# Fourteen of sixteen attention results turned by VectorE and a DMA round trip instead of TensorE

## The diff under test

The transposes of maps 0 to 13 leave TensorE. VectorE transposes `pre` in squares of 32 x 32 into `squares`; the whole tile is written to a DRAM buffer `shuffle` by one DMA and read back by four into `shuffled`, which puts every square on the right partitions. ScalarE's ReLU of those maps reads `shuffled` instead of `turn_ps`. Maps 14 and 15 are turned by TensorE as before. GpSimd also takes over the third group of value scalings from VectorE. The input gets a fifth buffer, and the orders of all five engines inside a stage are laid out anew: TensorE puts one group of attention products behind each block of scores, and ScalarE's ReLU comes after the seventh exponential instead of the third. Lines of the diff that only declare semaphores are left out.

```diff
...
 EPS_LN = 1e-5
-XSLOTS = 4
+XSLOTS = 5
+SQ = 32
 BV, BT, GAMMA, BETA, MEAN, VAR = range(6)
-def attention_kernel(nc, x, adj, wq_rep, vectors, out):
+def attention_kernel(nc, x, adj, wq_rep, vectors, shuffle, out):
     B, C, N = x.shape
...
     LAST = B - 1
+    QUADS = P // SQ
+    RUN = N // QUADS
+    SHUFFLED = LAST - 1
     assert C == P and N == 2 * BANK and NB == 8 and REP <= P and B >= 4 and B % 2 == 0
...
         pre = sb("pre", [P, NB, C])
+        squares = sb("squares", [P, QUADS, NB, SQ])
+        shuffled = sb("shuffled", [P, 2, QUADS, NB, SQ])
         y_sb = sb("y_sb", [P, 2, N])
...
         def _(sp):
+            def load_next(b):
+                sp.wait_ge(resid_done, b + 1)
+                sp.dma_start(x_sb[:, b % XSLOTS, :], x[b + XSLOTS]).then_inc(x_loaded[b % XSLOTS], 16)
+            def save_squares(b):
+                sp.wait_ge(squares_done, b + 1)
+                if b >= 2:
+                    sp.wait_ge(shuffle_loaded[b % 2], 16 * QUADS * (b // 2))
+                sp.dma_start(shuffle[b % 2].rearrange("q b c n -> (q b) (c n)"),
+                             squares[:, :, :, :].rearrange("p c k a -> p (c k a)")).then_inc(squares_saved, 16)
+            def load_shuffled(b):
+                sp.wait_ge(squares_saved, 16 * (b + 1))
+                if b >= 2:
+                    sp.wait_ge(relu_done, b - 1)
+                for c in range(QUADS):
+                    sp.dma_start(shuffled[c * SQ:(c + 1) * SQ, b % 2, :, :, :].rearrange("p q k a -> p q (k a)"),
+                                 shuffle[b % 2, :, :, c, :].rearrange("q b n -> b q n")
+                                 ).then_inc(shuffle_loaded[b % 2], 16)
+            def store(b):
+                sp.wait_ge(norm_done, b + 1)
+                sp.dma_start(out[b], y_sb[:, b % 2, :]).then_inc(stored[b % 2], 16)
             sp.dma_start(x_sb[:, 0, HALVES[0]], x[0][:, HALVES[0]]).then_inc(first_half_loaded, 16)
...
             for b in range(LAST):
-                if b + XSLOTS < B:
-                    sp.wait_ge(resid_done, b + 1)
-                    sp.dma_start(x_sb[:, b % XSLOTS, :], x[b + XSLOTS]).then_inc(x_loaded[b % XSLOTS], 16)
-                sp.wait_ge(norm_done, b + 1)
-                sp.dma_start(out[b], y_sb[:, b % 2, :]).then_inc(stored[b % 2], 16)
+                if b < SHUFFLED:
+                    save_squares(b)
+                if b >= 1 and b - 1 + XSLOTS < B:
+                    load_next(b - 1)
+                if b < SHUFFLED:
+                    load_shuffled(b)
+                if b >= 1:
+                    store(b - 1)
+            store(LAST - 1)
             sp.wait_ge(last_norm, 1)
...
                 add_bias(s + 1, 0)
-                add_bias(s + 1, 1)
+                scale_values(s, 2)
                 if s + 2 < B:
                     split_x(s + 2)
-                add_residual(s - 1)
+                add_bias(s + 1, 1)
                 if s >= 2:
...
                 scale_values(s + 1, 0)
+                add_residual(s - 1)
                 scale_values(s + 1, 1)
+            scale_values(LAST, 2)
             root(LAST - 2)
...
                     act.wait_ge(stored[p], 16 * (b // 2))
-                act.wait_ge(turned, b + 1)
-                act.activation(y_sb[:, p, :], turn_ps[:, :], ACT.Relu, bias=bn_shift[:, 0:1]).then_inc(relu_done, 1)
+                if b < SHUFFLED:
+                    act.wait_ge(shuffle_loaded[p], 16 * QUADS * (b // 2 + 1))
+                    act.activation(y_sb[:, p, :].rearrange("p (k q a) -> p q k a", k=NB, q=QUADS),
+                                   shuffled[:, p, :, :, :], ACT.Relu, bias=bn_shift[:, 0:1]).then_inc(relu_done, 1)
+                else:
+                    act.wait_ge(turned, 1)
+                    act.activation(y_sb[:, p, :], turn_ps[:, :], ACT.Relu,
+                                   bias=bn_shift[:, 0:1]).then_inc(relu_done, 1)
             def last_relu_of(g):
...
             for s in range(1, LAST):
+                if s + 2 < B:
+                    round_x(s + 2)
                 copy_vt(s + 1, 0)
...
                         copy_vt(s + 1, 1)
-                        if s + 2 < B:
-                            round_x(s + 2)
-                    if k == 2:
-                        relu(s - 1)
                     if k == 3 and s + 2 < B:
                         round_q(s + 2)
+                    if k == 6:
+                        relu(s - 1)
             relu(LAST - 1)
...
                 dve.reciprocal(values[:, p, lo:hi, C:C + 1], row_sum[:, p, lo:hi]).then_inc(recip_done, 1)
-            def scale_last_values(b):
-                p = b % 2
-                lo, hi = RECIP_GROUPS[2]
-                dve.wait_ge(recip_done, NR * b)
-                dve.wait_ge(vt_biased, 2 * b + 2)
-                dve.tensor_tensor(values[:, p, lo:hi, 0:C], vt[:, p, lo:hi, 0:C],
-                                  values[:, p, lo:hi, C:C + 1].broadcast_to([P, hi - lo, C]),
-                                  ALU.mult).then_inc(scaled_dve, 1)
             def combine(b, g):
...
                 if g == 0 and b >= 1:
-                    dve.wait_ge(turned, b)
+                    if b <= SHUFFLED:
+                        dve.wait_ge(squares_done, b)
+                    else:
+                        dve.wait_ge(turned, 1)
                 for j in range(lo, hi):
...
                 step.then_inc(pre_done, 1)
+            def turn_squares(b):
+                dve.wait_ge(pre_done, NO * (b + 1))
+                if b >= 1:
+                    dve.wait_ge(squares_saved, 16 * b)
+                dve.transpose(squares[:, :, :, :].rearrange("p c k a -> p k c a"),
+                              pre[:, :, :].rearrange("p k (c b) -> p k c b", c=QUADS)).then_inc(squares_done, 1)
             def statistics(b):
...
                 combine(s - 1, 2)
+                turn_squares(s - 1)
                 for k in range(NB):
...
                         row_recip(s, 2)
-                        scale_last_values(s)
-                    if k == 1 and s >= 2:
+                    if k == 2 and s >= 2:
                         statistics(s - 2)
...
                             split_q(s + 2, 0)
-                    if k == 5:
-                        if s + 2 < B:
-                            split_q(s + 2, 1)
+                    if k == 5 and s + 2 < B:
+                        split_q(s + 2, 1)
+                    if k == 6:
                         combine(s, 1)
-                    if k == 6 and s >= 2:
-                        normalise(s - 2, slice(0, N), norm_done)
-                    if k == 7:
+                        if s >= 2:
+                            normalise(s - 2, slice(0, N), norm_done)
                         row_recip(s + 1, 1)
+            row_recip(LAST, 2)
             combine(LAST - 1, 2)
             statistics(LAST - 2)
-            row_recip(LAST, 2)
-            scale_last_values(LAST)
             aggregate(LAST - 2)
...
             def project(b):
-                if b >= 3:
-                    pe.wait_ge(relu_done, b - 2)
-                else:
-                    pe.wait_ge(vt_copied, 2 * b)
+                pe.wait_ge(vt_copied, 2 * b)
                 pe.wait_ge(x_lo_done, b)
...
                     if g == 0 and c == lo and i == RECIP_GROUPS[0][0]:
-                        pe.wait_ge(scaled_pool, 2 * b - 1)
+                        pe.wait_ge(scaled_pool, NR * (b - 1) + 1)
                     if g == 0 and c == lo and i == RECIP_GROUPS[1][0]:
-                        pe.wait_ge(scaled_pool, 2 * b)
+                        pe.wait_ge(scaled_pool, NR * (b - 1) + 2)
                     if g == 0 and c == lo and i == RECIP_GROUPS[2][0]:
-                        pe.wait_ge(scaled_dve, b)
+                        pe.wait_ge(scaled_pool, NR * b)
                     attend_block(b, i, c)
             def turn(b):
-                pe.wait_ge(vt_copied, 2 * min(b + 3, B))
+                pe.wait_ge(vt_copied, 2 * B)
                 pe.wait_ge(pre_done, NO * b + NO)
...
             for s in range(1, LAST):
-                attend(s, 0)
                 for k in range(NB):
                     scores(s + 1, k)
-                    if k == 0:
-                        values_and_adj(s + 1, 0)
-                    if k == 1:
-                        attend(s, 1)
-                        values_and_adj(s + 1, 1)
-                    if k == 3:
-                        attend(s, 2)
-                        turn(s - 1)
-                    if k == 4:
-                        attend(s, 3)
-                        if s + 2 < B:
-                            project(s + 2)
-                        attend(s, 4)
-                    if k == 5:
-                        attend(s, 5)
-                    if k == 6:
-                        attend(s, 6)
-                    if k == 7:
-                        attend(s, 7)
+                    if k == 4 and s + 2 < B:
+                        project(s + 2)
```

(10 more changed lines are left out.)

## The computation

```python
x, adj, wq = inputs        # (128, 128, 1024), (128, 128), (32, 128); wv = wt = adj
x_q = einsum('dc,bcn->bnd', wq, x)
x_k = einsum('dc,bcn->bdn', wq, x)
attn = softmax(einsum('bnd,bdm->bnm', x_q, x_k), axis=-1)      # 1024 x 1024 for each map
attn = attn / (1e-9 + attn.sum(axis=1, keepdims=True))
x_v = einsum('dc,bcn->bdn', adj, x) + bv[None, :, None]
x_r = einsum('bdn,bnm->bdm', x_v, attn)
t = einsum('dc,bcn->bdn', adj, x - x_r) + bt[None, :, None]
t = (t - bn_mean) * rsqrt(bn_var + 1e-5) * gamma + beta        # per channel
h = x + relu(t)
out = layernorm(x + h, axis=-1)                                # over the 1024 points
```

## Baseline

| what | value |
|---|---|
| time, median of 3 executions | 395.21 us (395.09 to 395.43) |
| span of the profiled execution, slowest core | 394.2 us (other cores from 391.2) |
| TensorE matmul busy | 381.0 us, 97% |
| VectorE busy | 290.6 us, 74% |
| ScalarE busy | 247.1 us, 63% |
| GpSimd busy | 150.8 us, 38% |
| chain that ended last, by engine | TensorE 94%, VectorE 2%, DMA 1% |
| granted TensorE clock, mean of the slowest core | 0.987 |
| DMA moved | 17.41 MB, mean 44 GB/s |

### Its profile

The page is one execution under the profiler, slowest core; times in us unless marked ns, Lnnn a source line. Parts: engine busy times, 40 slices in busy tenths (PEclk is TensorE's granted clock), DMA queues, the critical chain, the costliest instruction groups (busy, mean ns, idle before and its releaser), DMA issues.

```text
span 394.2 us, 8319 instructions; the slowest of 8 cores (391.2 to 394.2 us)
## 1 busy us (share of the span) xinstructions
PE 381.0 (97%) x2943; PEld 360.5 (91%) x2943; DVE 290.6 (74%) x554; ACT 247.1 (63%) x364; POOL 150.8 (38%) x126
## 2 busy tenths in 40 slices
PE   6899999999999999999999999999999999999992
PEld 5689899999999999999999999999999999999992
DVE  2676876859688695968869596886958688695845
ACT  4587776584858657484865748486575847656311
POOL 1244235170623517062361705336170532615141
PEclk9799999999999999999999999999999999999998
DMA  6100001002003030200303011030301103010112
GB/s 184 41 3 0 2 2 53 2 2 91 17 0 109 2 106 2 76 32 2 108 0 108 2 62 47 0 109 2 106 2 53 55 2 109 0 55 2 54 55 106
DMA packets 5367, 17.41 MB, mean 44 GB/s; under 512 B 848, under 2 KB 976, under 8 KB 5328
## 3 DMA queue, kind: packets, MB, share of 16 engines
q1 hardware_dynamic: 5184, 16.64, 12.2%
q10 hardware_dynamic: 144, 0.26, 0.2%
HBM read 8.51 MB, written 8.39 MB: 43 GB/s over the span
## 4 chain that ended last, share of the span: by engine, by line
PE 94%; DVE 2%; DMA 1%; issue 1%; ACT 1%; DVEq 0%; SPq 0%; POOLq 0%; ACTq 0%
PE att_ps L706 58%; PE score_ps L680 15%; PE turn_ps L695 4%; PE turn_ps L696 4%; PE turn_ps L697 4%; PE turn_ps L755 3%; PE turn_ps L649 2%; PE turn_ps L650 2%; PE turn_ps L648 2%; DMA x_sb<-x 1%; PE score_ps L669 1%; DVE neg_max L436 0%; DVE last_stats L529 0%; ACT probs L347 0%; DVE y_sb L514 0%
## 5 line engine op out<-in xcount | busy, mean ns | idle before, releaser
L706 PEld LDWEIGHTS att_ps<-values,probs 128*128 128x128 f32 x2048 | 245.5, 191 | 9.3
L706 PE MATMUL att_ps<-values,probs 128*128 128x129 f32 x2048 | 246.4, 275 | 0.0
L347 ACT ACTIVATE probs<-score_ps,neg_max 128x1024 f32<-128x1024 f32 x128 | 142.8, 1116 | 76.7 <-DVE neg_max L436 76.7
L436 DVE TENSOR_REDUCE neg_max<-score_ps 128x1 f32<-128x1024 f32 x128 | 154.9, 1220 | 23.6 <-PE score_ps L680 23.1
L680 PE MATMUL score_ps<-qb,qa 96*128 96x512 f32 x256 | 84.5, 420 | 0.9 <-ACT probs L347 0.4
L257 POOL TENSOR_TENSOR values<-vt,values 128x512 f32<-128x512 f32 (+1 forms) x30 | 25.0, 833 | 130.0 <-DVE values L465 130.0
L241 POOL TENSOR_TENSOR vt<-vt,value_bias 128x512 f32<-128x512 f32 x32 | 40.9, 1280 | 78.7 <-ACT vt L337 78.7
L680 PEld LDWEIGHTS score_ps<-qb,qa 96*128 96x128 f32 x256 | 40.4, 192 | 3.2 <-issue 1.6
L337 ACT COPY vt<-turn_ps 128x1024 f32<-128x1024 f32 x32 | 32.4, 1011 | 16.7 <-PE turn_ps L697 16.7
L490 DVE SCALAR_TENSOR_TENSOR pre<-att_ps,col_inv,vt 128x128 f32<-128x128 f32 x128 | 37.6, 346 | 6.3 <-DVE col_inv L484 2.8
L695 PE MATMUL turn_ps<-w_hi,x_hi 128*128 128x256 f32 x128 | 38.2, 298 | 1.7 <-DVE w_lo L449 1.5
(11 more groups left out here) (69 smaller groups left out, 258.1 us busy)
## 6 DMA issues: line engine op xcount, KB each, us to landing
x_sb<-x SPq DMA_DIRECT2D x15, 512.0 KB, 5.2
out<-y_sb SPq DMA_DIRECT2D x15, 512.0 KB, 2.9
x_sb<-x SPq DMA_DIRECT2D x2, 256.0 KB, 3.8
out<-y_sb SPq DMA_DIRECT2D x1, 256.0 KB, 2.1
out<-y_sb ACTq DMA_DIRECT2D x1, 256.0 KB, 2.3
adj_sb<-adj SPq DMA_DIRECT2D x1, 64.0 KB, 4.6
wq_sb<-wq_rep SPq DMA_DIRECT2D x1, 48.0 KB, 2.8
vec<-vectors SPq DMA_DIRECT2D x1, 3.0 KB, 4.7
```

Source lines behind the costliest of these rows:

```text
L347: act.activation(probs[:, p, k, :], score_ps[:, k % 2, :], ACT.Exp, bias=neg_max[:, p, k:k + 1], accum_out=row_sum[:, p, k:k + 1]).then_in ...
L436: dve.tensor_reduce(neg_max[:, b % 2, k:k + 1], score_ps[:, k % 2, :], AX.X, ALU.max, negate=True).then_inc(max_done, 1)
L706: done = pe.matmul(att_ps[:, (b * NO + g) % 2, at:at + VW], probs[:, b % 2, i, j * P:(j + 1) * P], values[:, b % 2, i, :], start=(i == 0 a ...
```

## A guess before measuring

TensorE was taken to bound the kernel, 94% of the chain of waits, 23.1 us a map. 395.2 - 12.2 (transposes removed) + 1 (last stage) = 384.0 us, range 382.3 to 389.5.

## Measured

Run time went down by 1.7%.

| | before | changed |
|---|---|---|
| time, median of 4 executions | 395.15 us | 388.18 us (387.69 to 388.69) |
| ratio to before, 95% interval | | 0.9828 [0.9813, 0.9844] |
| span of the profiled execution, slowest core | 394.2 us | 387.1 us |
| TensorE matmul busy | 381.0 us | 372.6 us |
| VectorE busy | 290.6 us | 301.2 us |

The account below looks back on a forecast made before the run.

Parts of the forecast that it names:

- the transposes lie on the path, 14 x 0.87 = 12.2 us: TensorE's chain of waits: taking eight transposes, 0.87 us a map, away from 14 maps removes 12.2 us from the path.
- if nothing else becomes the limit: Condition on the 12.2 us gain: no other engine or path limits the kernel at 22.2 us a map.
- in the steady stages the rest fits, and only the last stage adds 1 us: GpSimd's late residual and value scalings fit in steady stages; the last, without scores between attention products, adds 1 us.
- GpSimd's scalings of the values: Groups two and three, pushed by the 2.38 us residual into the next stage, close before use; expected to fit in steady stages.
- VectorE's transpose costs 0.8 to 1.2 us and the round trip about 8 us, both beside the path: VectorE's 128x1024 transpose takes 0.81 to 1.22 us; store and load take 2.9 + 5.2 = 8 us, somewhat more for short pieces.
- the slack: Round trip: squares ready some 3 us into the stage, ReLU waiting until its seventh exponential, some 17 us in.
- Strongest way to the other side: the transpose costs several times a plain pass: VectorE's float32 transpose costs say 5 us, needing 22.8 us a map and delaying row maxima: 404 us; slower given 0.07.

## Afterwards

### Why the forecast was right in direction and range, and too high in the gain

The forecast was 384.0 us with a range of 382.3 to 389.5; 388.18 us was measured, so the gain was 7.0 us where 11.2 had been expected. One term of the sum came in for a reason that the forecast did not give, and the other was mis-sized.

**The main cause of the measured outcome** is shown by four combinations of two things, the orders of work and the eight TensorE transposes of 14 maps:

| time, us | transposes on TensorE | taken off |
|---|---|---|
| old orders | 395.1 | 394.5 |
| new orders | 400.2 (stand-in transposes) | 388.2 |

Taking the transposes off is worth 12.0 us in the new orders (400.2 - 388.2; the two profiled spans differ by 11.3) and nothing in the old ones (ratio 0.9998 [0.9983, 1.0012]). The new orders by themselves cost 5.1 us (400.2 - 395.1). The gain is 12.0 - 5.1 us, and neither half of the change is faster alone. "New orders" stands here for all the rest of the change: the orders of the five engines, the fifth input buffer, the third scaling on GpSimd, and VectorE's transpose with the round trip. The last two cost nothing that was measured: with the transpose, the write and the reads all taken out the changed kernel took 388.2 us as well.

**Step: the transposes lie on the path, 14 x 0.87 = 12.2 us.** Its size is right for the kernel as changed: 12.0 us were measured with stand-in transposes put back. Its ground, that the chain of waits before was TensorE end to end, was too weak. A map's scores are made in eight blocks into two buffers. In the old order the transposes filled the time in which the third block went through VectorE's row maximum and ScalarE's exponential before its buffer was free for the fifth. Without them TensorE had 2.7 us of work there, the way through the other two took 3.4 us (with ScalarE's rounding in it, and, with that moved ahead, with a wait for the row maximum in its place), and a stage, the work from one map's projection to the next one's, stayed at 23.1 us. Here a full engine in the chain hid a second path just under it. The forecast had the condition "if nothing else becomes the limit" but did not see that limit, and credited the new orders with nothing for lifting it; that nearly all of the 12.2 us came off all the same is luck as far as its reasoning goes. The new order of TensorE has two groups of attention products between those blocks, 4.5 us from the start of the third block to that of the fifth (214.20 to 218.70), and no wait. Which of the new orders suffice for that is not settled: with ScalarE's rounding moved ahead and a fifth input buffer, but TensorE's old order, the kernel without transposes still took 394.5 us. TensorE's even interleaving is what the traces point to; it was not tried alone without transposes.

**Step: in the steady stages the rest fits, and only the last stage adds 1 us.** This is the step that failed: the cost of the new orders came to 5.1 us instead of 1. What the forecast had named did fit, GpSimd's scalings of the values: in the whole trace TensorE waited for them once, 0.16 us, near the end. It had put at nothing what the new orders do to VectorE's releases. By the two traces the 5.1 us is made up of

- 12 stages that took off 0.60 us instead of 0.87, 3.2 us. VectorE's chain there is split, row maximum, split, row maximum and `combine` (a split takes the low part of a map's projection, `combine` scales the attention products and frees their bank). It lets the seventh exponential end only as the first scores of the next map are due, so their weight load is no longer hidden and their block takes 0.23 us more. Putting the attention products first moved the wait to the `combine` (388.5 us). Putting the second split behind the row maximum gave 22.29 us instead of 22.52 for the one stage that has no normalisation yet; in the others VectorE's normalisation and GpSimd's residual then ran into each other (405.5 us). So the cause is VectorE's chain there, shown by the wait that moved each time; no order tried removed it for the whole kernel.
- the stretch ahead of them, from the third projection to the fourth, which went from 19.39 to 19.77 us although it too lost its transposes: 0.38 + 0.87 = 1.25 us. TensorE's new order needs the next map's split projection at once, and waits 0.95 us for it. With the attention products first this stretch took 18.58 us.
- the end, from 55.51 us after the last projection to 55.40, where 0.87 should have come off: 0.76 us, near the 1 us expected, but only in part for the reason given. GpSimd's residual is indeed ahead of the scalings that the attention products wait for, and TensorE idles 0.16 us there; its next matmul starts 0.43 us after the one ahead, where 0.11 is usual. Another 0.24 us is the block of scores at a head again (0.70 us, at 341.80). The remaining 0.2 us were not traced.

The wait in that first stretch of the changed kernel, and the one at its end, from the timelines:

```profile
48.87 0.70 PE L726 MATMUL score_ps<-qb,qa 96*128 96x512 f32 x2 [0.95 <-DVE qb L480]
...
362.71 2.35 POOL L304 TENSOR_TENSOR y_sb<-y_sb,x_sb 128x1024 f32<-128x1024 f32 x1 [6.36 <-ACT y_sb L399]
365.02 1.19 POOL L297 TENSOR_TENSOR values<-vt,values 128x256 f32<-128x256 f32 x2
...
365.78 1.13 PE L752 MATMUL att_ps<-values,probs 128*128 128x129 f32 x8 [0.16 <-POOL values L297]
```

These sum to 5.2 us, and TensorE came to the third projection at 41.51 instead of 41.73 us, for reasons not looked into; 12.2 - 5.2 + 0.2 = 7.2, against 7.1 between the two spans.

**Step: VectorE's transpose costs 0.8 to 1.2 us and the round trip about 8 us, both beside the path.** Right. The transpose took 1.245 us, just above that estimate; the write landed in 2.9 us and each read in 3.0. In the stage from 206.59 us the write was issued at 210.98 and the last of the four reads at 216.85, which makes about 8.9 us by an estimate from these figures. The ReLU that reads the result started at 228.87, 22.3 us into the stage and not 17, so the slack was larger than the forecast had it. With transpose, write and reads all taken out the changed kernel took 388.2 us, as with them. The Trainium skill, page "VectorE: DVE Perf Modes", section "The three transpose paths", states that a VectorE transpose gives separate 32x32 blocks and not one 128x128 transpose. The changed kernel is built on this, with the round trip to put the squares in place; no run tests it apart.

**Strongest way to the other side: the transpose costs several times a plain pass.** It did not happen. The kernel could have become slower in another way, which was not named: the reordering itself.

### What to carry to other kernels

A chain of waits that is one engine end to end bounds what taking work off that engine can win; it does not promise it, since a path through the other engines may lie just under it. Before counting such a gain, take two uses of the same buffer and compare the work that is left between them, here 2.7 us, with the full latency of scores, maximum and exponential, here 3.4 us. When work is taken off and the order is changed too, price both apart: here they were worth 12.0 us and minus 5.1 us.

### What the runs showed of the hardware

- Of a float32 tensor_scalar of VectorE and a tensor_tensor of GpSimd, both 128x1024 from SBUF to SBUF, the one that started second was held up. The tensor_scalar takes 0.80 us alone and 2.78 us where it started 0.13 us into the other's 2.36 us, ending 0.55 us after it, in all 11 such meetings of that run. Where it started 0.11 us ahead, it took 0.80 us and the tensor_tensor 2.92 us. In the run that placed it ahead of VectorE's split and away from the residual, it took 0.81 us in every stage. The Trainium skill, page "GPSIMD Engine Reference", section "Specifications", states that the two engines share SBUF interfaces and that VectorE instructions in a two-port mode or with two SBUF inputs contend for them; this trace agrees that the two contend.
- Small shifts can start such a meeting: with one VectorE instruction of 1.22 us moved by one place, ScalarE's ReLU and GpSimd's residual came earlier, and a stage took 24.16 us instead of 22.53 in 10 of the 11 stages that have a normalisation; where the normalisation came first by 0.11 us, the stage took 22.67 us.
- A TensorE instruction whose wait ends just as it is due costs 0.23 us more than one whose wait ended earlier: 0.70 against 0.47 us for a block of scores, 2.02 against 1.79 us for 16 attention products.
